# Second key group placed by selection matmuls, query parts stored and loaded in two steps, half of w1 loaded before attention

## What was changed

The second group's keys are also made by selection matmuls, at units 2 and 4, and copied by ScalarE; the DRAM trip carries the six other groups. Query tiles 6 and 7 (the third part) are projected at units 3 and 5 rather than 14 and 17, the values move back by some units, and tiles 8 and 9 come at 18 and 23 rather than 22 and 27. Each query part is stored in one step of the SyncE queue and loaded in a later one, with the maxima's trips between. Four of the eight pieces of w1 are loaded during the embedding and the others at steps 2, 5, 8, 11; before, all eight came at steps 1 to 22. The absolute sums of w1 stand at steps -11, -8, -5, -2, 7, 12, 15, 20, before at 4, 7, 12, 15, 20, 23, 28, 31. From step 114 on each step handles its own two score items instead of items paired over two steps.

```diff
-W1_LOAD_AT, W1_LOAD_STEPS = 1, 3
+W1_ORDER, W1_EARLY = (4, 5, 6, 7, 0, 1, 2, 3), 4
+W1_LOAD_AT, W1_LOAD_STEPS = 2, 3
 LATER_AT = 78
 SLACK_STEPS = (4, 7)
-ABS_AT = (4, 71)
+W1_ABS_STEPS = [-11, -8, -5, -2, 7, 12, 15, 20]
+W2_ABS_AT = 71
 MEAN_AT = 3
-CLIP_FIRST, ROUND_EARLY = 39, 3
+CLIP_SLACK, CLIP_FIRST, ROUND_EARLY = (1, 5), 37, 3
...
+ALONE_AT = (STEPS - LEAD + 1) // 2 * 2
+
+
 def tick_items(k):
 
-    return [(k // 2 * 2 + h, 1 - k % 2) for h in range(2)]
+
+    return [(k, x) for x in range(ROW_TILES)] if k >= ALONE_AT else [(k // 2 * 2 + h, 1 - k % 2) for h in range(2)]
...
+    return 2 * k + x if k >= ALONE_AT else 2 * (k // 2 * 2 + 1 - x) + k % 2
...
+SELECTIONS, NEXT_KEYS = 2 + TILE_HEADS, 1 + TILE_HEADS
+PLACED_GROUPS = 2
...
-BESIDE = [(-1, "values", 0), (0, "query", 4), (1, "query", 5), (3, "values", 1), (4, "values", 2), (6, "values", 3),
-          (7, "values", 4), (9, "values", 5), (10, "values", 6), (12, "values", 7), (14, "query", 6), (17, "query", 7),
-          (22, "query", 8), (27, "query", 9), (34, "query", 10), (39, "query", 11), (50, "query", 12),
-          (55, "query", 13), (66, "query", 14), (71, "query", 15), (82, "query", 16), (87, "query", 17)]
+BESIDE = [(-1, "values", 0), (0, "query", 4), (1, "query", 5), (2, "keys", 0), (3, "query", 6), (4, "keys", 1),
+          (5, "query", 7), (6, "values", 1), (7, "values", 2), (9, "values", 3), (10, "values", 4), (12, "values", 5),
+          (13, "values", 6), (14, "values", 7), (18, "query", 8), (23, "query", 9), (34, "query", 10), (39, "query", 11),
+          (50, "query", 12), (55, "query", 13), (66, "query", 14), (71, "query", 15), (82, "query", 16),
+          (87, "query", 17)]
...
-        select = sb("select", [P, 1 + TILE_HEADS, 2, P], F16)
+        select = sb("select", [P, SELECTIONS, 2, P], F16)
...
-                                 k_parts[:, part, half * BANK:(half + 1) * BANK]).then_inc(S.k_st[half], 16)
+                                 k_parts[PLACED_GROUPS * HD:, part, half * BANK:(half + 1) * BANK]).then_inc(S.k_st[half], 16)
...
-                    sp.dma_start(k6[rows, 1:, half * BANK:(half + 1) * BANK],
-                                 A.k_dram[half, :, :, 1:].rearrange("i d g t -> (i d) g t"),
+                    sp.dma_start(k6[rows, PLACED_GROUPS:, half * BANK:(half + 1) * BANK],
+                                 A.k_dram[half].rearrange("i d g t -> (i d) g t"),
...
-            def move_queries(i):
-
-                m, half = query_half(i)
-                sp.wait_ge(S.qk_lo, i + 1)
-                for n in range(3):
-                    to, src = store_queries(m, half, n)
+            def store_part(n):
+
+                m, half = n % QM, n // QM
+                sp.wait_ge(S.qk_lo, (FIRST_PARTS + HT * n) if n else max(FIRST_QUERIES) + 1)
+                for i in range(3):
+                    to, src = store_queries(m, half, i)
                     sp.dma_start(to, src).then_inc(S.q_st[m][half], 16)
+
+            def load_part(n):
+
+                m, half = n % QM, n // QM
                 sp.wait_ge(S.q_st[m][half], 3 * 16)
+                placed = 0 if n else TILE_HEADS * HQ
                 for x in range(ROW_TILES):
                     to, src = load_queries(m, half, x)
-                    sp.dma_start(to, src).then_inc(S.q_load[m][half], 16)
+                    sp.dma_start(to[:, placed:], src[:, :, placed:]).then_inc(S.q_load[m][half], 16)
 
             sp.wait_ge(S.gather[WEIGHTS_AFTER], 16)
             sp.dma_start(wq[:, :, P:], rows_of(A.wq)[:, :, P:]).then_inc(S.proj_w[3], 16)
             sp.wait_ge(S.ones, 1)
             scale_rows()
             store_keys(0)
-            sp.wait_ge(S.qk_lo, max(FIRST_QUERIES) + 1)
-            for n in range(3):
-                to, src = store_queries(0, 0, n)
-                sp.dma_start(to, src).then_inc(S.q_st[0][0], 16)
+            store_part(0)
+            store_keys(1)
+            load_part(0)
             load_keys(0)
-            sp.wait_ge(S.q_st[0][0], 3 * 16)
-            for x in range(ROW_TILES):
-                to, src = load_queries(0, 0, x)
-                sp.dma_start(to[:, TILE_HEADS * HQ:], src[:, :, TILE_HEADS * HQ:]).then_inc(S.q_load[0][0], 16)
-            store_keys(1)
             load_keys(1)
+            store_part(1)
             for s in range(len(SEGMENTS)):
-                for step, kind, i in BESIDE:
-                    if kind == "query" and i % HT == HT - 1 and s == (step + UNITS - 1) // UNITS:
-                        move_queries(i)
                 place_max(s)
+
+                if s == 0:
+                    load_part(1)
+                part = s // 2 + 2
+                if part < QM * QH:
+                    (store_part if s % 2 == 0 else load_part)(part)
...
+            for t in range(TB):
+
+                pool.wait_ge(S.p_var, t + 1)
+                link(pool.tensor_scalar(col(veps, t), mv[:, t, 1:2], EPS, None, ALU.add))
+                link(pool.tensor_tensor(col(rstd, t), col(veps, t), neg_half[:], ALU.pow))
+                pool.tensor_scalar(col(shift, t), mv[:, t, 0:1], col(rstd, t), -1.0, ALU.mult,
+                                   ALU.mult).then_inc(S.p_rstd, 1)
+                if t == TB - 1:
+                    for piece in W1_ORDER[:W1_EARLY]:
+                        load_piece(0, piece)
+                    pool.wait_ge(S.ratio, 1)
...
+                later_piece, rest = divmod(k - W1_LOAD_AT, W1_LOAD_STEPS)
+                if rest == 0 and 0 <= later_piece < W_LOADS - W1_EARLY:
+                    if later_piece == 0:
                         pool.wait_ge(S.v_ps, TB)
                     pool.wait_ge(S.s2, 2 * k)
-                    load_piece(0, n)
+                    load_piece(0, W1_ORDER[W1_EARLY + later_piece])
...
-                for n in range(1 + TILE_HEADS):
-                    for i, part in enumerate((0, 1, 0) if n == 0 else (0, 0, 1)):
+                for n in range(SELECTIONS):
+                    keys = n in (0, NEXT_KEYS)
+                    for i, part in enumerate((0, 1, 0) if keys else (0, 0, 1)):
                         to = select[:, n, part, :].rearrange("p (x r) -> p x r", x=ROW_TILES)[:, :, i * HD:(i + 1) * HD]
-                        if n == 0:
-                            src = M.ident[:, 0:HD].unsqueeze(1).broadcast_to([P, ROW_TILES, HD])
+                        if keys:
+                            group = n // NEXT_KEYS
+                            src = M.ident[:, group * HD:(group + 1) * HD].unsqueeze(1).broadcast_to([P, ROW_TILES, HD])
...
+            def place_next(half):
+
+                act.wait_ge(S.next_selected, half + 1)
+                for x in range(ROW_TILES):
+                    rows = slice(x * TILE_ROWS, x * TILE_ROWS + PART_ROWS)
+                    act.activation(k6[rows, 1, half * BANK:(half + 1) * BANK], beside_bank("keys", half)[rows, :],
+                                   ACT.Copy).then_inc(S.next_placed, 1)
...
-                    act.wait_ge(S.ffn_w[w][c * W_LOADS // W_CHUNKS], 16)
-                    act.activation(abs_junk, chunk[c], ACT.Abs, accum_out=abs_part[:, w, c:c + 1]).then_inc(S.abs, 1)
+                    piece = W1_ORDER[c]
+                    act.wait_ge(S.ffn_w[w][piece], 16)
+                    if w + c:
+                        act.wait_ge(S.abs, w * W_CHUNKS + c)
+                    act.activation(abs_junk, chunk[piece], ACT.Abs, accum_out=abs_part[:, w, c:c + 1]).then_inc(S.abs, 1)
...
+            def next_keys(half):
+
+                for part in range(2):
+                    last = pe.matmul(beside_bank("keys", half), select[:, NEXT_KEYS, part, :],
+                                     k_parts[:, part, half * BANK:(half + 1) * BANK], start=(part == 0), stop=(part == 1))
+                last.then_inc(S.next_selected, 1)
...
                 if g == 0:
                     pe.wait_ge(S.placed, 3 * ROW_TILES)
                 elif g == 1:
+                    pe.wait_ge(S.next_placed, 2 * ROW_TILES)
+                elif g == PLACED_GROUPS:
...
-                pe.wait_ge(S.exp, item_of(k, 0) + 1)
+                pe.wait_ge(S.exp, max(item_of(k, x) for x in range(ROW_TILES)) + 1)
```

More of the change, by code:

```diff
@@ L101, in unit_place, with piece_steps @@
     return x, c // TILE_HEADS, c % TILE_HEADS
+ALONE_AT = (STEPS - LEAD + 1) // 2 * 2
 def tick_items(k):
-    return [(k // 2 * 2 + h, 1 - k % 2) for h in range(2)]
+    return [(k, x) for x in range(ROW_TILES)] if k >= ALONE_AT else [(k // 2 * 2 + h, 1 - k % 2) for h in range(2)]
 def item_of(k, x):
-    return 2 * (k // 2 * 2 + 1 - x) + k % 2
-def piece_steps(first):
-    return [k for k in range(first, STEPS) if k % TB in SLACK_STEPS][:W_CHUNKS]
+    return 2 * k + x if k >= ALONE_AT else 2 * (k // 2 * 2 + 1 - x) + k % 2
+def piece_steps(first, slack):
+    return [k for k in range(first, STEPS) if k % TB in slack][:W_CHUNKS]
 def weights_at(k, steps):
     return [(w, at.index(k)) for w, at in enumerate(steps) if k in at]
```

(54 more changed lines are left out.)

## What the kernel has to compute

```python
h = W_eff[x]                                  # embedding with 64 updated rows, x is (4, 1024), D = 512
h = h + attn(layernorm(h)) @ Wo               # 32 query heads, 8 key groups, head size 16
#   attn = softmax(q @ k.T * 16 ** -0.5) @ v
h = h + ffn(layernorm(h))                     # ternary weights, inner size 2048
#   wq = clip(round(w / mean(|w|)), -1, 1) * mean(|w|)   for w1 and w2
#   u = gelu(silu(bitlinear(x, w1) + b1)); out = bitlinear(layer_norm(u), w2) + b2
```

## Baseline

| | |
|---|---|
| time before, median of 3 | 368.36 us (367.89 to 370.76) |
| the profiled execution's own time | 368.3 us |
| its span, slowest core | 366.3 us (the cores 360.0 to 366.3) |
| busy: PE, DVE, ACT, POOL | 299.0, 277.6, 243.9, 110.0 us |
| first unit's matmul; last | 38.7 us; 247.6 us |
| last statistics of the embedding ready (POOL p_shift) | 25.97 us |
| first query part: issue of its loads (SPq L478) | 43.11 to 44.66 us |
| second half's keys: issue of the loads (SPq L436) | 49.34 to 50.16 us |
| share of the 16 DMA engines in use, 25 to 35 us; 35 to 50 us | 0.02; 0.45 |

### One profiled run, no edit

How to read it: one execution, slowest core, us unless ns; L and a number is a source line. 1 busy time by engine, 2 the same in 40 slices (tenths; PEclk the granted TensorE clock), 3 DMA queues, 4 the chain that set the end, 5 groups by cost and what they waited for, 6 DMA issues and landing times.

```text
span 366.3 us, 6037 instructions; the slowest of 8 cores (360.0 to 366.3 us)
## 1 busy us (share of the span) xinstructions
PE 299.0 (82%) x2201; PEld 127.9 (35%) x2209; DVE 277.6 (76%) x406; ACT 243.9 (67%) x449; POOL 110.0 (30%) x153
## 2 busy tenths in 40 slices
PE   4697948999299999899899899899997875587775
PEld 3286525533023233233332222223233322263543
DVE  4663844888349989989989999879485467879991
ACT  3276200498349978988899999768654984659442
POOL 7762000011000013223200000144250198809960
PEclk9999995699869999999999999969999995869699
DMA  5950561153432102422412333300000000000001
GB/s 114 197 129 5 143 123 30 40 149 116 102 77 85 42 7 63 138 80 82 137 60 39 123 118 118 115 19 15 2 0 2 0 0 1 0 2 29 0 30 57
DMA packets 15393, 23.68 MB, mean 65 GB/s; under 512 B 3364, under 2 KB 10756, under 8 KB 14980
## 3 DMA queue, kind: packets, MB, share of 16 engines
q0 software_dynamic: 3728, 14.94, 14.1%
q1 hardware_dynamic: 11636, 8.36, 9.0%
HBM read 19.70 MB, written 3.54 MB: 63 GB/s over the span
## 4 chain that ended last, share of the span: by engine, by line
PE 39%; DVE 22%; ACT 11%; issue 9%; POOL 9%; DMA 8%; SPq 2%; ACTq 0%; DVEq 0%; POOLq 0%
PE banks L1002 10%; PE banks L1034 10%; DVE unit_max L677 7%; ACT probs L817 4%; PE banks L1263 4%; DMA q_dram<-w2q 3%; PE banks L902 3%; PE banks L1018 3%; PE banks L1527 2%; DMA k<-k_dram 2%; DVE f_ymx L1447 2%; DMA q<-q_dram 2%; PE banks L893 2%; DVE max_parts L687 1%; PE banks L1519 1%
## 5 line engine op out<-in xcount | busy, mean ns | idle before, releaser
L677 DVE TENSOR_REDUCE unit_max<-banks 128x1 f32<-128x1024 f32 x128 | 149.9, 1214 | 27.0 <-PE banks L1002 26.7
L817 ACT ACTIVATE probs<-banks 128x512 f32<-128x512 f32 x256 | 136.8, 604 | 32.8 <-PE banks L1018 31.9
L1002 PE MATMUL banks<-k,q 48*128 48x512 f16 x256 | 81.1, 409 | 15.3 <-DMA q<-q_dram 7.5
L1018 PE MATMUL banks<-q,k 50*128 50x512 f16 x256 | 84.3, 397 | 9.2 <-ACT probs L817 6.3
L1034 PE MATMUL banks<-probs,v 128*32 128x256 f32 x1024 | 84.2, 402 | 3.5 <-ACT o L823 3.5
L1034 PEld LDWEIGHTS banks<-probs,v 128*32 128x32 f32 x1024 | 20.9, 109 | 53.2 <-ACT probs L817 31.4
L1002 PEld LDWEIGHTS banks<-k,q 48*128 48x128 f16 x256 | 14.7, 95 | 59.6 <-issue 39.8
L562 POOL TENSOR_SCALAR work<-work,w_scale 128x1024 f32<-128x1024 f32 x16 | 18.6, 1160 | 46.2 <-DVE w_scale L736 27.7
L1018 PEld LDWEIGHTS banks<-q,k 50*128 50x128 f16 x256 | 18.3, 94 | 28.1 <-ACT probs L817 18.8
L542 POOL DMA_DIRECT2D work<-in_w1t x8 | 4.4, 546 | 72.6 <-PE banks L1018 72.6
L902 PE MATMUL banks<-x_own_t,wq_sb 128*128 128x128 f32 x128 | 19.2, 296 | 1.3 <-DVE attn L700 0.8
(11 more groups left out here) (179 smaller groups left out, 430.5 us busy)
## 6 DMA issues: line engine op xcount, KB each, us to landing
work<-in_w1t POOLq DMA_DIRECT2D x8, 512.0 KB, 5.0
work<-in_w2t POOLq DMA_DIRECT2D x8, 512.0 KB, 4.1
q_dram<-w2q SPq DMA_DIRECT2D x24, 64.0 KB
k<-k_dram SPq DMA_DIRECT2D x4, 336.0 KB, 5.6
q<-q_dram SPq DMA_DIRECT2D x14, 96.0 KB
wo_sb<-in_wo POOLq DMA_DIRECT2D x1, 1024.0 KB, 8.0
b_sb<-in_b POOLq DMA_DIRECT2D x1, 1024.0 KB, 6.0
ln_g_sb<-in_ln_g POOLq DMA_DIRECT2D x1, 1024.0 KB, 6.1
```

What stands on the lines that cost most here:

```text
L677: dve.tensor_reduce(unit_max[:, s % 2, c:c + 1], banks[:, bank:bank + 2, :], AXY, ALU.max).then_inc(S.s1_read, 1)
L817: act.activation(probs[:, k % SLOTS, x], score_bank(use_at["item", k, x]), ACT.Exp).then_inc(S.exp, 1)
L1002: last = pe.matmul(banks[:, S1_BANKS[n % 2] + half, :], q6[rows, queries, g * TILE_HEADS + j, a * P:(a + 1) * P], k6[rows, g, half * BANK: ...
L1018: pe.matmul(score_bank(use), k6[rows, g, kt * P:(kt + 1) * P], q6[rows, half, g * TILE_HEADS:(g + 1) * TILE_HEADS, :], start=True, stop=Tr ...
```

## Measured

Change in run time: -4.4%.

The kernel after takes 352.45 us (median, 351.54 to 352.92) against 368.89 us for the kernel before in the same comparison: ratio 0.9558, 95% interval 0.9489 to 0.9626, or 16.4 us less. The profiled execution's span on its slowest core is 349.5 us against 366.3; the mean granted clock of its cores is 0.946 to 0.970, before 0.910 to 0.938.

What follows compares the result with a forecast made beforehand. Two DRAM trips were taken to hold up the kernel, TensorE idle and its clock halved at each gap. Gains of 4 + 7 + 1 + 1 = 13 us, 12.5 kept for contention, gave 356 us, range 350.5 to 362.

Steps and rivals of the forecast that it cites:

- unit 8 ready near 51 us: At unit 8, first of the second key group: no key trip needed, start near 51 us, gain 5 us.
- A new wait at unit 16: At unit 16: query part loaded behind the first maxima trip, wait 1 to 2 us, start near 64.5 instead of 68.7.
- The second gap: At unit 32: third query part stored and loaded long before, 7 us gained, and about 1.5 us from the clock behind.
- The lead ahead of unit 32: Before unit 32: 4 us ahead at unit 16, plus 1 in the sum for the stretch between the gaps.
- the units from 16 to 31: Stretch between the gaps: fewer projections and one absolute sum fewer gain 1 to 2 us, 1 in the sum.
- Units 8 to 15: Units behind the first gap: about 12 us at full clock, so unit 16 is ready near 63 us.
- held back for contention: Deduction from the summed gain: of 13 us, 12.5 are kept.
- move along unchanged: The rest of the kernel: counted in steps, it moves along unchanged.
- What half clock costs: Behind each gap: clock halved, eight projection matmuls 2.00 us against 1.10; about 1.5 us back after the second gap.
- The way to slower: Prologue w1 loads delay key and query trips; SyncE queue makes units 8, 16, 32 wait: about 373 us; slower 0.03.

## Review

### Why the prediction was right, and where it fell short

**The cause.** The kernel before stood still twice in attention, because data on its way through DRAM came late: unit 8 waited 5.7 to 7.1 us on the eight cores for keys, unit 32 6.5 to 8.5 us for queries. TensorE then ran at half clock for a while. The change removes both waits, the first by making the second group's keys with selection matmuls, the second by projecting and storing the query part long before it is needed and loading it in a later step; and the time falls from 368.89 to 352.45 us. With the keys' DRAM trip put back alone the kernel took 359.27 us; with the query parts stored and loaded in one go again, at their old units, 359.69; with both put back 364.12.

**What the keys' selection gives.** The forecast had unit 8 ready near 51 us without a wait. It came so: it starts at 51.5 us on the median core (49.9 to 52.1), 4.9 us sooner than before, and TensorE is busy 4.82 of the 5 us from 50 to 55, at full clock.

**A new wait at unit 16.** The forecast put unit 16 at 64.5 us, held 1 to 2 us by a query part loaded behind the first maxima trip. On the slowest core it starts at 64.98, after 2.7 us of waiting; on the eight cores the wait is 0.7 to 2.9 us. On the median core it starts at 63.4: the maxima trip, the issue and the load took 10.5 us from the end of segment 0, where the forecast had 5, 1.5 and 6. So the mechanism is the one that was forecast, and its price a little lower.

**The second gap.** The forecast gave 7 us for the wait and 1 to 1.5 for the clock behind it. The eight units from unit 32 on, which hold both, shrink by 8.5 us (21.0 to 12.5). The sum hit, its shares less so: with the wait of the kernel before filled by useless matmuls these units took 18.3 us at or near full clock, so by that run some 2.7 us belong to the clock and 5.8 to the wait (roughly, as unit 32 came 0.4 us sooner behind its segment there). That the two errors cancel is luck. Also, splitting the trip into a store and a later load is not the only part of the change that shortens that wait. With keys and queries both back as before and only the rest of the change left (w1's steps, both key stores ahead of the first loads, the order of the last steps), unit 32 waited 2.2 to 2.8 us, not 6.5 to 8.5, as the trip in front of it was shorter (maxima 1.93 us instead of 4.91, store 4.12 instead of 4.58, load 4.70 instead of 6.05). A likely reason, not shown by a run of its own, is that w1's loads end sooner and leave the DMA engines to that trip. It fits the stores (in the kernel before 5.6 to 6.4 us with w1 pieces in flight, from the first issue to that of the load, and 4.0 to 4.1 for the store at 57 us with none). It is not the whole of the maxima's share: elsewhere a maxima trip took 1.9 us with a w1 piece in flight. The forecast took the trip's length as fixed. In the full change this doesn't matter, as the trip is no longer waited for: with w1 loaded as before and all else changed, the kernel took 350.67 us.

**Where the sum was low.** The forecast was 356 us, 12.5 us less, and 16.4 came; the range from 350.5 to 362 held it. On the median core the missing 3.9 us are these. The lead ahead of unit 32 was to be 4 and 1, so 5 us, and was 6.2 (the last unit of segment 3 done at 87.6 us, before 93.8). Of these 1.2 us, 0.9 are there at unit 16 already, which was to be 4 us ahead and is 4.9 (63.4 and 68.3), as its query part landed sooner than forecast; the units from 16 to 31 give 1.3 us for 1. Units 8 to 15 took 10.8 us where about 12 were forecast, but that only lengthened the wait of unit 16, which starts when its query part lands. The second gap brought 8.6 us for 8. Half a us was held back for contention and not needed. From unit 40 to unit 119 the work was to move along unchanged, and the lead went from 14.8 to 15.2 us: 0.4. Behind that the lead grows to the spans' 16.4 us (363.1 and 346.7): 1.2 more, for which no cause was found. The five terms, 1.2, 0.6, 0.5, 0.4 and 1.2, make up the 3.9. With the old pairing of the last steps the time was 353.17 us, the same within its interval, so the pairing is not it. The kernel before with its two waits filled also gained more by its time (4.6 us) than by the end of segment 4 (2.7), though its later work is that of the kernel before; so this part may be scatter between executions, which is not shown.

**What half clock costs.** The forecast took it from eight projection matmuls, 2.00 us at half clock and 1.10 at full. Measured alone, by filling both waits of the kernel before with useless matmuls, the full clock is worth 4.6 us (364.30 against 368.92), over a quarter of the whole gain. That is what is left of it at the end: the eight units behind the first wait took 3.1 us less and those behind the second 2.7 less, but 2.6 us were lost again at once behind the first, as unit 16 then had to wait 0.5 to 1.8 us for its own query part, with half clock behind that wait on seven of eight cores. The Trainium skill, "TensorE: Matmul & The Clock Gate", section "Why this matters for your kernels", tells the reader to avoid idle gaps between bursts of matmuls; the filled gaps agree with it.

**The way to slower.** The feared delay of the key and query trips by w1's early 2 MB did not come: the last unit of segment 0 is done at 52.5 us on the median core with the early loads and without them. Before the change it was done at 50.3, though. Of these 2.2 us, 0.8 are there at the first unit's start (39.6 and 38.8 us; 40.0 with w1 loaded as before, so the early loads are not what delays it). With the keys back through DRAM the segment ends at 51.3: 1.3 us go with the selections and their copies.

### What to carry to other kernels

A wait for a transfer costs its idle time and the half clock behind it; price the two apart, and look at once for the next unit that the time gained will run into. Where trips are chained in one queue, issue the store as soon as its data stand and the load one step later, between the trips that others wait for. A part undone alone doesn't tell its share when two parts shorten the same wait: undoing the w1 steps alone cost nothing, undoing the keys and queries together cost 11.7 of the 16.4 us, and the rest of the change, which holds the w1 steps, kept part of the wait of unit 32 away.

### What was not expected of the hardware

Short waits can be enough for the clock to fall. In the kernel after, unit 16 waits 1.1 us on cores 2 and 3 alike. The windows of core 2 and then of core 3:

```profile
66.00:68.00 2.00, 2.00 (x14) 1.18 (x13) 1.23 (x1) 0.78 (x2) 0.00 (x0) 0.50 0.95 190
```

```profile
66.00:68.00 2.00, 2.00 (x25) 0.45 (x22) 1.71 (x3) 1.96 (x5) 0.54 (x1) 1.00 0.24 67
```

Core 2 is at half clock behind it and core 3 is not, and segment 2 takes 12.1 us on the one and 10.7 on the other. In the kernel with the query parts stored and loaded in one go again, and two projections gone from units 3 and 5, the clock fell in segment 1 on seven of eight cores (its mean over that segment is 0.73 to 0.92) with no wait for a transfer ahead of it, behind pauses of some 0.5 us between pairs of unit matmuls; the eighth core had such a pause too and kept its clock. In the kernel after, which has the two projections there, the clock of that segment is 1.00 on all eight cores. So side work that seems to burden TensorE may also be what keeps its clock up.
